# Key-major causal mask on GpSimd with a ring of three groups, an alternating order of TensorE's work, and softmax sums inverted on 16 columns

**Profile.** One profiled execution on the slowest core, in us unless ns is written; L12 is line 12 of the kernel. 1 busy time (PEld: TensorE's weight loads), 2 busy tenths in 40 slices (PEclk: granted clock), 3 DMA queues, 4 the chain that ended last, 5 costly groups with the idle time before them and its releaser, 6 DMA issues. The chain is left out here.

```text
span 2858.8 us, 51268 instructions
## 1 busy us (share of the span) xinstructions
PE 2631.9 (92%) x16384; PEld 1614.4 (56%) x16385; DVE 1562.0 (55%) x2843; ACT 1066.3 (37%) x2153; POOL 659.2 (23%) x1022
## 2 busy tenths in 40 slices
PE   2999999999999999999999999999999999917997
PEld 2654565447554765466545755475546654416886
DVE  2566446644565356644664556445663566436665
ACT  2245323541345224532454134523453244413333
POOL 2111131213111221122121311122112310133665
PEclk9999999999999999999999999999999999958999
DMA  8422152314331242215231433134221421035443
GB/s 289 116 75 85 46 164 65 99 53 127 104 97 47 70 144 71 101 35 152 70 93 56 134 93 104 45 88 131 76 85 52 130 71 60 23 122 175 147 146 113
DMA packets 131006, 282.95 MB, mean 99 GB/s; under 512 B 33026, under 2 KB 42242, under 8 KB 128452
## 3 DMA queue, kind: packets, MB, share of 16 engines
q1 hardware_dynamic: 100920, 208.62, 23.7%
q0 software_dynamic: 28304, 70.64, 8.2%
q10 hardware_dynamic: 1536, 0.53, 0.1%
HBM read 133.04 MB, written 47.53 MB: 63 GB/s over the span
## 5 line engine op out<-in xcount | busy, mean ns | idle before, releaser
L638 ACT ACTIVATE probs<-score 128x512 f32<-128x512 f32 (+3 forms) x1536 | 690.8, 489 | 813.0 <-PE score L944 513.8
L695 DVE TENSOR_REDUCE tile_max<-maxp 128x1 f32<-128x512 f32 (+3 forms) x1072 | 678.8, 658 | 495.9 <-PE maxp L929 344.4
L940 PE MATMUL score<-q_stack,k_stack 97*128 97x512 f32 (+2 forms) x1536 | 549.1, 411 | 17.6 <-ACT probs L638 16.2
L880 PE MATMUL proj<-xt,w_qk 128*128 128x512 f32 x1536 | 460.6, 415 | 63.2 <-DMA w_qk<-w_qk_parts 49.7
L924 PE MATMUL maxp<-k_stack,q_stack 96*128 96x512 f32 (+2 forms) x1360 | 459.5, 392 | 4.4 <-DVE tile_max L695 3.9
L924 PEld LDWEIGHTS maxp<-k_stack,q_stack 96*128 96x128 f32 x1360 | 237.0, 190 | 296.1 <-issue 217.4
L940 PEld LDWEIGHTS score<-q_stack,k_stack 97*128 97x128 f32 x1536 | 290.5, 194 | 196.8 <-ACT probs L638 177.3
L880 PEld LDWEIGHTS proj<-xt,w_qk 128*128 128x128 f32 x1536 | 282.3, 194 | 120.2 <-DMA w_qk<-w_qk_parts 49.4
L962 PE MATMUL y_ps<-probs,v 128*32 128x512 f32 (+3 forms) x3072 | 328.1, 499 | 8.9 <-DVE rows L719 7.9
L962 PE MATMUL den_ps<-probs,ones_f 128*32 128x512 f32 (+3 forms) x3072 | 327.1, 498 | 0.0
L377 POOL DMA_DIRECT2D q_stack<-parts x256 | 126.6, 504 | 535.5 <-DVE parts L682 533.4
(11 more groups left out here) (138 smaller groups left out, 2295.2 us busy)
## 6 DMA issues: line engine op xcount, KB each, us to landing
w_qk<-w_qk_parts SPq DMA_DIRECT2D x64, 512.0 KB, 3.6
q_stack<-w_vo_parts SPq DMA_DIRECT2D x16, 2048.0 KB, 7.8
q_stack<-parts SPq DMA_DIRECT2D x512, 64.0 KB, 2.4
k_stack<-parts SPq DMA_DIRECT2D x512, 64.0 KB, 2.4
got<-dispatched SPq DMA_DIRECT2D x75, 257.0 KB, 2.7
xt_raw<-x_t SPq DMA_DIRECT2D x32, 512.0 KB, 5.4
q_stack<-parts POOLq DMA_DIRECT2D x256, 64.0 KB, 2.4
k_stack<-parts POOLq DMA_DIRECT2D x256, 64.0 KB, 2.3
```

What stands on the lines that cost most here:

```text
L638: nc.scalar.activation(probs[:, 4 * (n % 2) + h, c:BANK], score[h % 2][:, c:BANK], ACT.Exp, scale=SCALE).then_inc(exp_done.sem, 1)
L695: nc.vector.tensor_reduce(tile_max[:, j, heads[0]:heads[-1] + 1, qb], tiles, AX.X, ALU.max)\
L880: mm = nc.tensor.matmul(proj[bank][:, :], w_qk[:, o, ws, k, :], xt[:, xs, k, t * BANK:(t + 1) * BANK], start=c == 0, stop=c == 3 * KT - 1)
L940: mm = nc.tensor.matmul(score[h % 2][:, c0:BANK], k_st[u % SETS][0:3 * DH + 1, h, kb * P:(kb + 1) * P], q_st[u % SETS][0:3 * DH + 1, h, t ...
```

**Starting point.**

| what | value |
|---|---|
| time, median of 3 runs | 2857.95 us (2856.2 to 2862.14) |
| profiled execution: its own time, its span | 2860.82 us, 2858.8 us |
| TensorE busy | 2631.9 us (92%) |
| VectorE, ScalarE, GpSimd busy | 1562.0, 1066.3, 659.2 us |
| key-major masks, L944 | 1024 matmuls, 237.0 us busy |
| query-major masks, L929 | 1024 matmuls, of them 912 into `maxp` with 160.4 us busy |
| reciprocals of the sums, L729 | 256, 242.1 us busy |
| granted TensorE clock, mean | 0.972 |

**Reference program.**

```python
attn = jnp.einsum('bhqd,bhkd->bhqk', Q, K) * scale
attn = jnp.where(causal, attn, -inf)
y = jnp.einsum('bhqk,bhkd->bhqd', jax.nn.softmax(attn, axis=-1), V)
x = layernorm(x + y.transpose(0, 2, 1, 3).reshape(B, S, D) @ W_O.T)
probs = softmax(x @ router_w.T + router_b); top1 = argmax(probs)
x = layernorm(x + (x @ expert_w[top1].T + expert_b[top1]) * max(probs))
```

**Patch.** Three things are changed. The key-major mask is no longer added on TensorE; GpSimd sets the masked part of `probs` to zero behind the exponential, `probs` holds three groups and not two, and the weighing comes two groups later. GpSimd's program therefore follows the groups, and its transfers and splits are placed at set groups. TensorE's order within a group is fixed: query-major tiles ahead of each score tile, then a projection or a weighing, and each query-major mask directly behind its matmul. The sums in `den_ps` are transposed in 32 x 32 squares by VectorE, inverted on 16 columns, transposed back and multiplied in one instruction, in place of ScalarE's copy and four pairs of reciprocal and product. The scratch for GpSimd's DMA descriptors is set to 8192.

```diff
-        probs = sb("probs", [P, 8, BANK])
+PROBS = 3
+LAG = PROBS - 1
+        probs = sb("probs", [P, 4 * PROBS, BANK])
+        inv = sb("inv", [P, BANK // DH])
...
+        SENT_AT = {4: (0, 1), 6: (2,), 11: (3,)}
+        SPLIT_AT = {4: (0, 1), 6: (2,), 11: (3,)}
...
+        def share(due, h):
+
+            return due[len(due) * h // 4:len(due) * (h + 1) // 4]
...
+        def diagonal(j):
+
+            t, kb = SCORE_GROUPS[j]
+            return kb * P >= t * BANK
+
+        def masks_up_to(u, j):
+
+            return 2 * (DIAGONAL * u + sum(map(diagonal, range(j + 1))))
...
+                def keep_causal(u, j):
+
+                    t, kb = SCORE_GROUPS[j]
+                    n = GROUPS * u + j
+                    c = column(kb, t)
+                    for h in (0, 2):
+                        pool.wait_ge(exp_done.sem, exp_done.at(b, 4 * n + h + 2))
+                        hold(pool, held_pool)
+                        block = probs[:, 4 * (n % PROBS) + h:4 * (n % PROBS) + h + 2, c:c + P]
+                        nc.gpsimd.affine_select(out=block, in_=block, compare_op=ALU.is_ge, fill=0.0, base=0,
+                                                pattern=[[0, 2], [1, P]], channel_multiplier=-1)\
+                            .then_inc(probs_masked.sem, 1)
+
+                def low_y(tb):
+
+                    pool.wait_ge(y_high.sem, y_high.at(b, tb + 1))
+                    nc.gpsimd.tensor_tensor(parts[:, tb % 2, LO, :], rows[:, tb, 0:D],
+                                            parts[:, tb % 2, HI, :].bitcast(F32), ALU.subtract)\
+                        .then_inc(y_low.sem, 1)
...
-                send(b, 1)
+                for i in range(4):
+                    send(b, 1, i)
                 wait_job(pool, b, proj_full, ("v", 6))
                 hold(pool, held_pool)
                 wait_job(pool, b, proj_full, ("v", 7))
                 hold(pool, held_pool)
-                send(b, 2)
-                hold(pool, held_pool)
-                weighed(pool, b, GROUPS)
-                hold(pool, held_pool)
-                send(b, 3)
-                for k in range(0 if last else KT):
-                    split_low(k, xt_high.at(b, k + 1))
-                for tb in range(ROWT):
-                    pool.wait_ge(y_high.sem, y_high.at(b, tb + 1))
-                    nc.gpsimd.tensor_tensor(parts[:, tb % 2, LO, :], rows[:, tb, 0:D],
-                                            parts[:, tb % 2, HI, :].bitcast(F32), ALU.subtract)\
-                        .then_inc(y_low.sem, 1)
+                for u in range(UNITS):
+                    for j in range(GROUPS):
+                        if diagonal(j):
+                            keep_causal(u, j)
+                        if u + 2 < UNITS:
+                            if u and j == HALF0:
+                                weighed(pool, b, GROUPS)
+                                hold(pool, held_pool)
+                            for i in SENT_AT.get(j, ()):
+                                send(b, u + 2, i)
+                        if u == 2 and not last:
+                            for k in SPLIT_AT.get(j, ()):
+                                split_low(k, xt_high.at(b, k + 1))
+                        if u == UNITS - 1:
+                            for tb in HIGH_GROUP.get(j, ()):
+                                low_y(tb)
+                for tb in range(QUARTER, ROWT):
...
-                def copy_sums(n):
-
-                    weighed(act, b, GROUPS * (n // HALVES) + (HALF0 if n % HALVES == 0 else GROUPS))
-
-                    act.wait_ge(y_ready.sem, y_ready.at(b, QUARTER * n))
-                    nc.scalar.activation(sums[:, :], den_ps[:, :], ACT.Copy).then_inc(sums_copied.sem, 1)
...
-                        if n >= 2:
-                            weighed(act, b, n - 1)
+                        weighed(act, b, max(n - PROBS + 1, 0))
                         for h in range(4):
                             c = column(kb, t)
                             act.wait_ge(score_full.sem, score_full.at(b, 4 * n + h + 1))
-                            nc.scalar.activation(probs[:, 4 * (n % 2) + h, c:BANK], score[h % 2][:, c:BANK],
+                            nc.scalar.activation(probs[:, 4 * (n % PROBS) + h, c:BANK], score[h % 2][:, c:BANK],
                                                  ACT.Exp, scale=SCALE).then_inc(exp_done.sem, 1)
...
-                def divide(n, tiles=range(QUARTER)):
-
-                    for t in tiles:
-                        cols, count = slice(t * P, (t + 1) * P), QUARTER * n + t + 1
-                        if t == 0:
-                            dve.wait_ge(sums_copied.sem, sums_copied.at(b, n + 1))
-                            dve.wait_ge(y_copied.sem, y_copied.at(b, n + 1))
-                        nc.vector.reciprocal(sums[:, cols], sums[:, cols]).then_inc(recip_done.sem, 1)
-                        dve.wait_ge(recip_done.sem, recip_done.at(b, count))
-                        nc.vector.tensor_tensor(y_of(n)[:, t, :], y_of(n)[:, t, :], sums[:, cols], ALU.mult)\
-                            .then_inc(y_ready.sem, 1)
+                squares = lambda a: a.rearrange("p (c r) -> p c r", r=DH)
+
+                def turn_sums(n):
+
+                    dve.wait_ge(y_ready.sem, y_ready.at(b, n))
+                    nc.vector.transpose(sums[:, :], den_ps[:, :]).then_inc(sums_copied.sem, 1)
+
+                def divide(n):
+
+                    dve.wait_ge(sums_copied.sem, sums_copied.at(b, n + 1))
+                    nc.vector.reciprocal(inv[:, :], squares(sums[:, :])[:, :, 0]).then_inc(recip_done.sem, 1)
+                    dve.wait_ge(recip_done.sem, recip_done.at(b, 2 * n + 1))
+                    nc.vector.transpose(squares(sums[:, :]), inv[:, :].unsqueeze(2).to_broadcast([P, BANK // DH, DH]))\
+                        .then_inc(recip_done.sem, 1)
+                    dve.wait_ge(recip_done.sem, recip_done.at(b, 2 * n + 2))
+                    dve.wait_ge(y_copied.sem, y_copied.at(b, n + 1))
+                    nc.vector.tensor_tensor(y_of(n), y_of(n), sums[:, :].rearrange("p (t q) -> p t q", q=P), ALU.mult)\
+                        .then_inc(y_ready.sem, 1)
...
+                        if u and j == LAG:
                             copy_y(2 * u - 1)
-                        if j == HALF0 + 1:
+                            turn_sums(2 * u - 1)
+                        if j == HALF0 + LAG:
                             copy_y(2 * u)
+                            turn_sums(2 * u)
                             if u == UNITS - 1:
                                 divide(2 * u)
                         due = maxima(u, j)
-                        for n, i in enumerate(due[0:3]):
+                        for i in due[0:3]:
                             reduce_tile(u + 1, i)
-                            if u and j < 4 and n == 1:
-                                divide(2 * u - 1, [j])
-                        if u == UNITS - 1 and j == 1:
+                        if u and j == LAG + 1:
                             divide(2 * u - 1)
...
+                        if u < UNITS - 1 and j == HALF0 + LAG + 1:
...
-                    if diag is not None:
-                        for place in range(len(heads)):
+                        if diag is not None:
                             mm = nc.tensor.matmul(bank[:, place * cols + diag:place * cols + diag + P], ident_b[:, :], mask_qk[:, :],
                                                   start=False, stop=True, skip_group_check=True)
                     mm.then_inc(max_full.sem, 1)
...
-                    mm = nc.tensor.matmul(score[h % 2][:, c0:BANK], k_st[u % SETS][0:3 * DH + 1, h, kb * P:(kb + 1) * P],
-                                          q_st[u % SETS][0:3 * DH + 1, h, t * BANK + c0:(t + 1) * BANK],
-                                          start=True, stop=True)
-                    if kb * P >= t * BANK:
-                        mm = nc.tensor.matmul(score[h % 2][:, c:c + P], ident_b[:, :], mask_kq[:, :],
-                                              start=False, stop=True, skip_group_check=True)
-                    mm.then_inc(score_full.sem, 1)
-
-                def weigh(u, j, sums_too):
-
+                    nc.tensor.matmul(score[h % 2][:, c0:BANK], k_st[u % SETS][0:3 * DH + 1, h, kb * P:(kb + 1) * P],
+                                     q_st[u % SETS][0:3 * DH + 1, h, t * BANK + c0:(t + 1) * BANK],
+                                     start=True, stop=True).then_inc(score_full.sem, 1)
...
                     if not sums_too:
                         pe.wait_ge(exp_done.sem, exp_done.at(b, 4 * (n + 1)))
+                        if diagonal(j):
+                            pe.wait_ge(probs_masked.sem, probs_masked.at(b, masks_up_to(u, j)))
...
-                        work = [(lambda p=p: project(b, u + 2, p // 3, third(p % 3)), 4) for p in made]
-                        tile = [(lambda h=h: score_tile(u, j, h), 1) for h in range(4)]
```

(84 more changed lines are left out.)

**After the run.** The kernel now needs 2.9% more time.

| | time, median | ratio to before (95% interval) | mean granted clock |
|---|---|---|---|
| before | 2857.07 us (8 runs) | 1 | 0.972 |
| changed | 2941.97 us (8 runs, 2933.85 to 2947.8) | 1.0289 (1.0272 to 1.0307) | 0.934 |

The kernel became 85 us slower. First the page of the changed kernel: busy us (share of the span) and count by engine, and TensorE's granted clock in 40 slices, in tenths.

What follows compares the result with a forecast made beforehand. TensorE was taken to bound the attention loop; -133 - 10 + 23 + 66 + 24 + 8 = -22 us gave 2836 us, range 2790 to 2883; faster by over 0.2% 0.62, within 0.2% 0.08, slower 0.30.

Steps and rivals of the forecast that it cites:

- the late tile: Last key tile of units 2 and 3, sent behind group 11's mask: TensorE waits 4.1 us, 16 times, +66 us.
- The strongest way to the other side: Late key tile stalls TensorE 7 us, not 4.1, through slower GpSimd masks and issues: 46 us more, 2882 us; slower 0.30.
- The masks' price: 1024 key-major masks leave TensorE's path at 0.04 + 0.09 = 0.13 us each: -133 us.
- The alternating query-major masks: On TensorE, ten query-major masks per unit alternating with their matmuls cost 0.07 us more each, 32 units: +23 us.
- A late load of x: Low part of x waits for group 4; ScalarE holds up exponentials about 3.5 us in 7 batches: +24 us.
- The copy of `y_ps`: y_ps is copied with half a group to spare: +8 us.
- The waits for exponentials: More even order and longer ring should hide most of TensorE's small waits on ScalarE: -10 us.
- the cheaper reciprocals: VectorE's cheaper reciprocals were taken to be off the path, with no term in the sum.
- the order, the ring and the late loads: Order and ring hide TensorE's waits on ScalarE, -10 us; late x load +24 us; y_ps copy +8 us.

**Why the prediction was wrong.**

**The main cause of the outcome.** GpSimd sends the last key tile of the next unit behind the last mask of the running unit. TensorE idles for it 16 times, 4.0 us each, 64 us in all; and each of these waits ends in a stretch at half of TensorE's clock. With the tile sent two groups earlier and nothing else changed, the kernel took 2788 us and not 2942. With the tile left late, but TensorE kept busy with useless matmuls through the wait, it took 2847 us. So the idling costs about 64 us by itself and some 99 us more through the clock, and together they turn a gain into a loss of 85 us.

**The failed step: the wait was priced at its own length.** The prediction found the late tile and gave it 4.1 us, 16 times, +66 us; measured were 16 waits and 63.6 us. The length came out right partly by luck: in the first batch the tile landed 4.7 us behind the end of the last score tile and not 5.6, and TensorE had 0.8 us of work left and not 1.5. The prediction then went on as if TensorE's speed behind the wait were what it had been ahead of it. The strongest way to the other side was made a longer wait, and not a slower TensorE after it. The trace shows the granted clock at 1.00 ahead of the wait and at 0.50 behind it, for about 7 us behind the first wait of the first batch and about 17 us behind the second (4 to 7 us and 17 to 24 us over all eight batches); the mean clock fell from 0.972 to 0.934. The Trainium skill, page "TensorE: Matmul & The Clock Gate", section "HAM oscillation — how this bites in real kernels", describes this for another kernel: bursts of matmuls with a wait for DMA between them start at the lower clock each time. This trace agrees, 16 times of 16. The Trainium skill, in the same section, puts the cost at half of the time at the low clock. Here 389 - 142 = 247 us less of it (mean clock 0.934 against 0.975 with TensorE kept busy) gave back 99 us, two fifths. Some 15 us of the 247 lie inside the waits, where a lower clock costs nothing; why the rest costs a little less than half was not measured.

**The masks' price was too high.** The 1024 key-major masks that leave TensorE were priced at 0.13 us each, -133 us: 0.04 us for the mask and 0.09 us by which the score tile behind it takes longer. With the masks left out of the kernel before, 80 us went, 0.08 us each, so this term made the forecast 53 us too low. The price was read in a row of masked score tiles. Where a weighing follows a pair of masked tiles, the pair lost 0.10 us per mask, with 256 columns (0.61 to 0.41 us) and with 512 (0.83 to 0.64 us) alike, and a single tile ahead of a weighing lost 0.07 us. Another 9 us went into longer waits for the exponentials (16.2 to 25.4 us). What the rest of the 53 us went into was not taken apart.

**The alternating query-major masks were priced about right.** To put each query-major mask directly behind its matmul was priced at +23 us; by itself in the kernel before it cost 22 us, with an interval of 16 to 35.

**The small terms were off in size, and one in sign.** A late load of x was to hold up the exponentials for 24 us. ScalarE did wait for it in seven batches, but 6.5 us in total; in the first batch the wait for the load ended 3.6 us after the issue (265.96 to 269.52 us), where the prediction had 5.4. The copy of `y_ps` was to cost 8 us; TensorE's wait for it fell instead, from 7.9 to 1.4 us. The waits for exponentials, which were to shrink by 10 us, went only from 16.2 to 14.1 us, and waits of the query-major tiles for VectorE's maxima rose from 3.9 to 22.5 us, which the prediction did not name.

**The sum as measured.** -80 (masks) + 22 (alternation) + 64 (waits) + 99 (clock) = 105 us, against 85 measured. The 20 us that are left are a gain of the order, the longer ring, the cheaper reciprocals, or of masks that are worth more in the new order than in the old. These were not run apart, and it stays open. For the order, the ring and the late loads together the prediction had +22 us (-10 + 24 + 8).

**What to carry to other kernels.**

When a change lets TensorE idle for several microseconds in a stretch where it did not idle before, look at the granted clock behind gaps of that length, and price what follows as well as the gap: here the part behind was one and a half times the gap. A transfer that the next stage waits for should not be queued behind the last work of the running stage on the same engine; place it by the stage that needs it. And read an instruction's price at each kind of place where it stands, with what follows it there, not at the first one that the timeline shows: a mask reads as 0.13 us in a row of masked tiles and cost 0.07 to 0.10 us ahead of a weighing.

**What the runs showed of the hardware.**

- The busy share does not show a halved clock: the 5 us from 175 us on read 5.00 us busy with 18 matmuls at a clock of 0.50, and 5.00 us busy with 35 matmuls at 1.00 when TensorE was kept busy through the wait. The count and the granted clock do.
- Waits of like length were followed by low stretches of different length. In the first batch of the changed kernel a wait of 3.95 us ended at 174.83 us and the clock was back at 1.00 in the window from 182.5 us; one of 3.94 us ended at 239.25 us, and the clock stayed at 0.50 until after 255 us, with TensorE busy without a gap. The same holds in every batch: 4 to 7 us behind the first wait, 17 to 24 us behind the second. What differs is TensorE's work: projections of 512 columns (L914) stand behind the first wait and none behind the second. Whether that is the reason was not tried.
- The clock fell behind shorter waits too. With the key tile sent two groups earlier, a wait of 1.10 us ended at 1425.96 us, and the clock was at 0.50 from 1430 to 1447 us with TensorE busy throughout. In the changed kernel it was at 0.50 from 905 to 915 us, and no wait in the 10 us before was longer than 0.7 us.
- A wait can be made cheaper with work of no use: 16 matmuls of 512 columns ahead of each wait made the kernel 99 us faster.
- A masking matmul of 128 columns costs the matmul behind it more than itself: in a row of masked 512-column tiles the next tile started 0.04 us after the mask, and the mask after that 0.32 us on and not 0.23. Ahead of a weighing a pair of masks cost 0.10 us each, with 256 and with 512 columns.
- VectorE's 32 x 32 transposes of 128x512 took 0.71 us, from PSUM and from SBUF alike, and the reciprocal of 128x16 took 0.25 us, against 0.95 us for one of 128x128.
